# The end of the third neighbour sum and the experts in one block of a two-layer graph network

### What does this kernel compute?

```python
# N = 6250 nodes, E = 100000 edges sorted by dst, D = 512, 16 experts
def _L1_gnn_ref(x, edge_index, num_nodes, alpha, W, b):
    agg = jax.ops.segment_sum(x[src], dst, num_segments=num_nodes)
    deg = jax.ops.segment_sum(jnp.ones_like(dst, dtype=x.dtype), dst, num_segments=num_nodes)
    agg = agg / jnp.maximum(deg, 1.0)[:, None]
    return x + alpha * (agg @ W.T + b)

def _L1_ffn_ref(x, switch_w, switch_b, expert_w, expert_b):
    probs = softmax(xf @ switch_w.T + switch_b)
    route_probs, routes = jnp.max(probs, -1), jnp.argmax(probs, -1)
    oh = jax.nn.one_hot(routes, E, dtype=jnp.int32)
    pos = jnp.take_along_axis(jnp.cumsum(oh, axis=0), routes[:, None], axis=1)[:, 0] - 1
    capacity = int(1.2 * N / E)                        # 468 rows of an expert
    buf = jnp.zeros((E, capacity, D)).at[routes, pos].set(xf)
    y = jnp.einsum('ecd,efd->ecf', buf, expert_w) + expert_b[:, None, :]
    gathered = y[routes, jnp.minimum(pos, capacity - 1)]
    return jnp.where((pos < capacity)[:, None], gathered, xf) * route_probs[:, None]

# x = x + _L1_gnn_ref(_layernorm(x), ...);  x = x + _L1_ffn_ref(_layernorm(x), ...)
```

### What was edited?

The bodies written out behind the loop end with tile 46 (group 6, place 4), and what follows is written as a sequence of its own on each engine. In it the last two tiles' sums and products come first, then the rest of group 5's logits, then group 6's norm, turns and logits, with the turns of group 6 going by turns into two buffers (`pX` and `pT`), and group 6's token values are made ahead of its map. The expert stage has no barrier and no block of its own: its tiles lie where the sum's memory was, the weights of experts 0 and 1 are loaded when the sums no longer need that memory, and expert 0's weights are turned between the turns of group 6. TensorE loads the next unit's entry behind the eighth of the 14 products of a visit, not after the unit; it no longer waits for `added` in each visit, and VectorE has that wait ahead of `oh`. The bias, in three bf16 parts, lies on three partitions and is added by one product instead of three.

```diff
                     enter(i)
                     body(i)
                 leave()
-                for i in range(G - 1, G + 2):
-                    body(i)
+                body(G - 1, range(G - 2))
 
...
+                def gather(e, m):
+                    n, at = sizes[m], e * ET + m
+                    nc.gpsimd.indirect_dma_start(er[0:n, e % 2, m, :], None, x3_rows,
+                                                 bass.IndirectOffsetOnAxis(ap=index[0:n, 0, at:at + 1], axis=0)).then_inc(er_in[e % 2][m], 16)
+
+                for k in range(G):
+                    pool.wait_ge(o_out[k], (G - 2) * 16)
+                    pool.wait_ge(x3_out[k], G * 16)
+                pool.wait_ge(s["tok_out"], G * 16)
+                pool.wait_ge(s["indexed"], 1)
+                for e in range(2):
+                    for m in range(ET):
+                        gather(e, m)
+                for k in range(G):
+                    pool.wait_ge(o_out[k], G * 16)
+                for f, e, m, n in experts:
+                    pool.wait_ge(es["y"], f + 1)
+                    nc.gpsimd.indirect_dma_start(out, bass.IndirectOffsetOnAxis(ap=index[0:n, 1, f:f + 1], axis=0), ye[0:n, m, :], None,
+                                                 bounds_check=N - 1, oob_is_err=False).then_inc(e_out[m], 16)
+                    if e + 2 < NX:
+                        gather(e + 2, m)
+                for m in range(ET):
+                    pool.wait_ge(e_out[m], NX * 16)
...
+
+                def load_weights(e):
+                    sp.dma_start(we[:, e % 2, :, :], expert_w[e].rearrange("(m p) d -> p m d", p=P)).then_inc(ew_in[e % 2], 16)
+
+                def load_bias(e):
+                    sp.dma_start(be[:, e % 2, :], expert_b[e].partition_broadcast(P)).then_inc(eb_in[e % 2], 16)
+
+                load(G - 1, G - 1)
+                keep(G - 1, G - 4)
+                finish(G - 3, G - 2)
+                keep(G - 1, G - 3)
+                finish(G - 3, G - 1)
                 for k in range(G):
-                    sp.wait_ge(x3_out[k], G * 16)
-                    sp.wait_ge(o_out[k], G * 16)
+                    sp.wait_ge(o_out[k], (G - 2) * 16)
+                sp.wait_ge(s["rows_ready"], CQ + NT)
+                for e in range(2):
+                    load_weights(e)
+                    load_bias(e)
+                keep(G - 1, G - 2)
+                keep(G - 1, G - 1)
+                place(G - 2, None)
+                place(G - 1, None)
+                for i in range(G - 2, G):
+                    for k in range(G):
+                        finish(i, k)
+                for e in range(2, NX):
+                    sp.wait_ge(es["wT_ps"], (e - 1) * DK)
+                    load_weights(e)
+                    sp.wait_ge(es["biased"], (e - 1) * ET)
+                    load_bias(e)
...
             def _(pe):
@@ -1757,7 +1850,6 @@
                         with pe.Fori(0, tiles):
                             v = count(pe, at_visit, CN * NT)
                             wait_alone(pe, s["oh_ready"], v + 1, s["fence_pe"])
-                            wait_alone(pe, s["added"], v + 1, s["fence_pe"])
                             to = v % 2
                             for c in range(Q):
...
                                         start=(c == 0 and m == 0), stop=(c == Q - 1 and m == 1))
+                                if c == Q // 2 and m == 1:
+                                    load_ahead(ahead_unit, unit(pe, u + 1))
                             last.then_inc(s["mm_done"], 1)
                             pe.reg_mov(at_visit, v + 1)
                         pe.reg_mov(at_unit, u + 1)
-                        load_ahead(ahead_unit, unit(pe, u + 1))
                     if not isinstance(T, int) or T + 1 < NT:
                         load_ahead(ahead_tile, tile_units(pe, T + 1))
 
@@ -1787,16 +1880,16 @@
                     wait_alone(pe, s["x3"], T + FREE, s["fence_pe"])
                     for c in range(DK):
                         nc.tensor.matmul(pW[:], aT[:, k % 2, c, :], wgT[:, c, :], start=(c == 0), stop=False)
-                    for m in range(3):
-                        last = nc.tensor.matmul(pW[:], tri[0:1, 1, :], bg3[0:1, m, :], start=False, stop=(m == 2))
-                    last.then_inc(s["conv"], 1)
+                    nc.tensor.matmul(pW[:], tri[0:3, 1, :], bg3[:], start=False, stop=True).then_inc(s["conv"], 1)
...
                 def turn(i, k):
                     T = i * G + k
                     wait_alone(pe, s["xf"], T + 1, s["fence_pe"])
-                    wait_alone(pe, s["xT"], T + FREE, s["fence_pe"])
+                    two = isinstance(i, int) and i == G - 1 and k > 0
+                    wait_alone(pe, s["xT"], T + FREE - int(two), s["fence_pe"])
+                    into, _ = turned_rows(i, k)
                     for c in range(DK):
-                        last = nc.tensor.transpose(pX[:, c, :], xf[:, k % 2, c * P:(c + 1) * P], ident[:])
+                        last = nc.tensor.transpose(into[:, c, :], xf[:, k % 2, c * P:(c + 1) * P], ident[:])
                     last.then_inc(s["xT_ps"], 1)
...
+                sums(G - 1, G - 1)
+                turn_sums(G - 1, G - 2)
+                convolve(G - 1, G - 3)
+                turn_sums(G - 1, G - 1)
+                convolve(G - 1, G - 2)
+                convolve(G - 1, G - 1)
+                logits(G - 2, 3)
+                for k in range(4, G):
+                    turn(G - 2, k)
+                    logits(G - 2, k)
+                turn_weights(0, 0)
+                turn_weights(0, 1)
+                turn(G - 1, 0)
+                cumulate(G - 2, None)
+                for k in range(1, G):
+                    turn(G - 1, k)
+                    if k in (4, 5):
+                        turn_weights(0, k - 2)
+                    logits(G - 1, k - 1)
+                fill(G - 2, None)
+                logits(G - 1, G - 1)
+                cumulate(G - 1, None)
+                fill(G - 1, None)
+                turn_rows(*experts[0])
+                for f, e, m, n in experts:
+                    if f + 1 < len(experts):
+                        turn_rows(*experts[f + 1])
+                    if e + 1 < NX:
+                        turn_weights(e + 1, m)
+                    product(f, e, m, n)
 
...
+                scale(G - 1, G - 2)
+                sums_out(G - 1, G - 2)
+                residual(G - 1, G - 2)
+                scale(G - 1, G - 1)
+                sums_out(G - 1, G - 1)
+                residual(G - 1, G - 1)
+                finish(G - 3, G - 2)
+                finish(G - 3, G - 1)
+                norm(G - 2, 5)
+                turn(G - 2, 4)
+                norm(G - 2, 6)
+                turn(G - 2, 5)
+                turn(G - 2, 6)
+                copy_weights(0, 0)
+                copy_weights(0, 1)
+                stats(G - 1, None)
+                norm(G - 1, 0)
+                norm(G - 1, 1)
+                turn(G - 1, 0)
+                routes(G - 2, None)
+                for k in range(1, G):
+                    turn(G - 1, k)
+                    if k in (4, 5):
+                        copy_weights(0, k - 2)
+                    if k + 1 < G:
+                        norm(G - 1, k + 1)
+                routes(G - 1, None)
+                for i in range(G - 2, G):
+                    for k in range(G):
+                        finish(i, k)
+                norm_rows(*experts[0])
+                norm_rows(*experts[1])
+                copy_rows(*experts[0])
+                for f, e, m, n in experts:
...
-                for m in range(3):
-                    own.step(nc.vector.tensor_copy(bg3[0:1, m, :], res[0:1, 0, :]))
+                dve.wait_ge(s["const"], 1)
...
+                own.step(nc.vector.tensor_copy(bg3[:], res[0:3, 0, :]))
+                own.step(nc.vector.tensor_tensor(res[0:3, 0, :], res[0:3, 0, :], bg3[:], ALU.subtract))
+                own.step(nc.vector.tensor_scalar(bg3[:], bg3[:], third_one[:, 0:1], None, ALU.mult))
+                for m in range(1, 3):
+                    own.step(nc.vector.tensor_copy(bgp[:, 0, :], res[0:3, 0, :]))
                     if m < 2:
-                        own.step(nc.vector.tensor_tensor(res[0:1, 0, :], res[0:1, 0, :], bg3[0:1, m, :], ALU.subtract))
+                        own.step(nc.vector.tensor_tensor(res[0:3, 0, :], res[0:3, 0, :], bgp[:, 0, :], ALU.subtract))
+                    own.step(nc.vector.tensor_scalar(bgp[:, 1, :], bgp[:, 0, :], third_one[:, m:m + 1], None, ALU.mult))
+                    own.step(nc.vector.tensor_tensor(bg3[:], bg3[:], bgp[:, 1, :], ALU.add))
                 dve.sem_inc(s["bg3"], 1)
-                dve.wait_ge(s["const"], 1)
...
                 def add_pending(v):
 
                     wait_alone(dve, s["mm_done"], v + 4, s["fence_dve"])
-                    wait_alone(dve, s["added"], v + 1, s["fence_dve"])
```

(141 more changed lines are left out.)

176 lines of the change are left out of this document (32 added, 144 removed).

### Where does the old version spend its time?

One profiled execution on the slowest core, in us unless ns is written; L12 is line 12 of the kernel. 1 busy time (PEld: TensorE's weight loads), 2 busy tenths in 40 slices (PEclk: granted clock), 3 DMA queues, 4 the chain that ended last, 5 costly groups with the idle time before them and its releaser, 6 DMA issues. The chain is left out here.

```text
span 5522.6 us, 57890 instructions
## 1 busy us (share of the span) xinstructions
PE 3081.0 (56%) x16427; PEld 2150.1 (39%) x16428; DVE 1949.7 (35%) x3559; ACT 1045.6 (19%) x1671; POOL 2163.7 (39%) x2185
## 2 busy tenths in 40 slices
PE   8610003552000211118999999995766677766679
PEld 7600003552000100016778777783223323322367
DVE  7400005889200000003444545443222333233256
ACT  2200002560000000002233333231001111111244
POOL 0177771000577777770000000003555555555144
PEclk9955556785555555558999999997888888888789
DMA  2200001120100000002222222224555565565355
GB/s 85 38 9 9 8 5 28 47 80 0 27 3 3 3 7 3 7 7 74 84 100 88 90 83 100 90 85 139 174 174 166 175 187 175 179 183 162 101 189 153
DMA packets 249383, 458.28 MB, mean 83 GB/s; under 512 B 93498, under 2 KB 115114, under 8 KB 249150
## 3 DMA queue, kind: packets, MB, share of 16 engines
q0 software_dynamic: 112384, 235.97, 16.6%
q1 hardware_dynamic: 136766, 219.40, 12.2%
HBM read 388.49 MB, written 73.25 MB: 84 GB/s over the span
## 5 line engine op out<-in xcount | busy, mean ns | idle before, releaser
L1665 POOL DMA_INDIRECT rows<-xn_rows,srcT x784 | 743.3, 948 | 603.7 <-DVEq L1942 354.4
L117 POOL DMA_INDIRECT msg_c<-hid_rows,srcT x784 | 811.6, 1035 | 258.8 <-issue 248.6
L1764 PE MATMUL pV<-rows,oh 128*128 x2240 | 619.3, 429 | 305.2 <-issue 228.4
L1092 PE MATMUL pG<-parts,los 128*128 128x200 bf16 x1920 | 253.3, 288 | 503.1 <-issue 418.6
L117 POOL DMA_INDIRECT msg_b<-hid_rows,srcT x464 | 472.0, 1017 | 150.8 <-issue 145.0
L1651 POOL IOTA bases<- 128x49 f32 x1 | 0.2, 178 | 1309.7 <-POOLq L336 1309.7
L1327 PE MATMUL acc<-wd,hT 128*128 128x512 f32 x1617 | 433.5, 411 | 130.1 <-issue 127.7
L1764 PEld LDWEIGHTS pV<-rows,oh 128*128 x2240 | 237.4, 107 | 676.0 <-issue 508.0
L1302 PE MATMUL pG<-xT,wgu_hi 128*128 128x512 f32 (+1 forms) x1232 | 376.2, 385 | 124.0 <-issue 80.4
L1302 PE MATMUL pU<-xT,wgu_hi 128*128 128x512 f32 (+1 forms) x1232 | 372.6, 382 | 123.7 <-issue 65.2
L1092 PEld LDWEIGHTS pG<-parts,los 128*128 128x128 bf16 x1920 | 199.7, 113 | 551.9 <-issue 447.6
(11 more groups left out here) (361 smaller groups left out, 4658.8 us busy)
## 6 DMA issues: line engine op xcount, KB each, us to landing
wd<-wd_rows SPq DMA_DIRECT2D x154, 512.0 KB
we<-in_L_ffn_expert_w SPq DMA_DIRECT2D x16, 1024.0 KB
msg_c<-hid_rows,srcT POOLq DMA_INDIRECT x784
x_rows<-xr SPq DMA_DIRECT2D x49, 256.0 KB
xn_rows<-pair SPq DMA_DIRECT2D x49, 256.0 KB
rows<-xn_rows,srcT POOLq DMA_INDIRECT x784
res<-x_rows SPq DMA_DIRECT2D x49, 256.0 KB
x_rows<-agg SPq DMA_DIRECT2D x49, 256.0 KB
```

The lines of the kernel that those rows point to most:

```text
L117: nc.gpsimd.indirect_dma_start(msg[:, c, :], None, table, bass.IndirectOffsetOnAxis(ap=srcT[:, c:c + 1], axis=0)).then_inc(landed[u % 2], 16)
L1092: last = nc.tensor.matmul(into, los[:, g % 2, b, k * P:(k + 1) * P], parts[:, j, b].rearrange("p f h -> p (f h)"), start=(b == 0 and j == ...
L1665: nc.gpsimd.indirect_dma_start(rows[:, u % RING, c, :], None, xn2_rows, bass.IndirectOffsetOnAxis(ap=srcT[:, u * Q + c:u * Q + c + 1], axi ...
L1764: last = nc.tensor.matmul(pV[:, ds(to, 1), :].rearrange("p a d -> p (a d)"), oh[:, ds(to, 1), c, :].rearrange("p a d -> p (a d)"), rows[:, ...
```

### How fast was the old version?

| what | value |
|---|---|
| median of 3 runs | 5531.99 us (5521.39 to 5532.98) |
| the profiled execution's own time | 5524.31 us |
| its span | 5522.6 us |
| mean granted clock of TensorE | 0.76 |
| busy: PE, PEld, DVE, ACT, POOL | 56%, 39%, 35%, 19%, 39% |
| first visit of the third sum to the last | about 3790 to 5170 us |
| tail and passage | 5170 to 5284 us |
| experts | 5284 to 5523 us |
| PE busy in 5240:5260 us | 2.8 of 20 us |
| PE busy in 5300:5500 us | 200.0 of 200 us |

### What was expected?

It took no engine as full in the third sum, with GpSimd and the products waiting, and the experts as full on TensorE. 5532 - 25 (sum) - 30 (tail) = 5477 us, range 5435 to 5512.

### Did it help?

About level: a run takes 0.32% more time than it did.

The changed kernel took 5550.5 us (5541.4 to 5559.95), the kernel before 5532.81 us (5521.39 to 5544.45) on the same chip, with 20 runs of each. The ratio is 1.0032, with a 95% interval of 1.0025 to 1.0039: slower by 18 us, where 55 us less were forecast. The profiled execution's span is 5538.9 us, against 5522.6 us.

A forecast was written before the change was run, and what follows sets the result against it.

The forecast's parts named there:

- the saving in the sum: Third sum: moving the unit entry's load and dropping the wait may save 0.3 us on each of 160 visits, about 45 us.
- the 70 us that the forecast took off TensorE: Third sum: about 25 us from bias products plus about 45 us from entry and wait; a third to half counted, 25 us.
- The rival: Third sum: mid-visit loads cost about 0.7 us each, stores delay first rows; sum loses 110 us, 5587 us total; slower: 0.03.
- from the first gather to the first product: Passage to the experts: took 15 us, still needs about 13, as the output's last stores share the DMA.
- The moved wait: Third sum: the dropped wait, counted together with the unit entry, may save 0.3 us on each of 160 visits.
- The bias: Third sum: three products of 0.82 us per tile become one of about 0.3, about 25 us of TensorE time over 49 tiles.
- The tail: From the third sum's end to the experts: the new order and the passage together give about 30 us.
- The last tile's products: Tail: run back to back, they should end near 5186 instead of about 5201.
- the index comes 15.6 us sooner: Tail: the index was forecast near 5240 instead of 5255.75, 13 to 15 us earlier.
- the barrier and what lay at the block's start: Passage to the experts: gathers start at once after the index instead of 13.5 us later, removed whole.
- The experts: Expert stage: full on TensorE, keeps its time.

### Why was the prediction wrong?

**The main cause.** The change is slower because TensorE now loads the next unit's table entry behind the eighth of the 14 products of every visit. Put into the kernel before by itself, this edit made it 0.69% slower (0.43% to 0.94%), about 38 us; with the load put back behind the unit, the changed kernel was 0.24% faster than the kernel before instead of 0.32% slower. That eats the whole gain of the new tail.

**The step that failed** was the saving in the sum: "The unit entry and the dropped wait may save another 0.3 us on each of 160 visits, about 45 us". It took the 214.2 us in which the products wait at issue for time that the loads of the entry cause, which no row said, and it put the price of the load in its new place at nothing. That price was 75 us over the sum: the mean step from the eighth to the ninth product went from 0.29 to 0.75 us in 160 visits.

What the load's leaving gives back is less than it looks. Each load, with all that belongs to it, takes some 0.8 us of the queue, and 113 of them make 90 us behind the units. The time between visits did shrink by 63 us, close to the 70 us that the forecast took off TensorE. But two kernels traced on one chip, which differ by the place of the load and by the bias product, show what such a figure is made of: the time between visits shrank by the same 63 us there, but of TensorE's idle time before the visits' first products only 23 us less were spent at issue, and 46 us less in waits for VectorE's addition, which the stall within the visit had covered. The loss within the visits, 111 us, outweighs all of it: 75 us behind the eighth product and 37 us in the other steps, which stay unexplained (9 us between the two kernels on one chip).

Between the products the load is hidden only if the queue stands further ahead of them than the load takes, about 0.94 us with the register work around it. In the kernel after, the queue began the load 0.91 us before the eighth product started in the median of the visits, and 2.9 us before it at most. In the 100 visits in which the first eight products follow each other every 0.22 us (granted clock 1.0, the 2.4 GHz level) the step grew from 0.22 to 0.50 us in the median; in the 43 at 0.43 us a product (granted clock 0.5, the 1.2 GHz level) it stayed at 0.43 us, since there the queue was 1.9 us ahead. And most of the loss lies where the queue itself is slow: in 34 visits the load took 1.2 us of the queue or more, and their steps make 65 us together; in the 126 others the mean step is 0.44 us. (In 12 visits the step took over 2.5 us, 49 us together; ten of them are among the 34.) Loading per visit instead of per unit also makes it 161 loads instead of 113; no run separates the number of loads from their place.

**The rival was the outcome.** The prediction told this mechanism as its way to the other side, with 0.7 us for each of 160 visits, and gave it three chances in a hundred. As a mechanism it was nearly right (0.47 us a visit); its net, 85 us lost in the sum, was too high, as 48 us were lost, and its other half, stores that hold back the experts' first rows, did not come (13.8 us from the first gather to the first product, where 13 were forecast). A saving and a loss argued from the same unread interval deserved like chances. A count would have helped: one load per visit instead of one per unit, in the middle of products that followed each other every 0.3 us.

**The moved wait** was counted as a saving with the load. It costs: alone in the kernel before it made it 0.25% slower (0.11% to 0.40%), 14 us. TensorE is spared a wait, but VectorE must see its own addition finished before it may start the ones (`oh`, the matrix of the next visit). Where nothing else stands between, that step went from 0.25 to 0.57 us, while the step from the products to the addition, which lost the wait, went from 0.60 to 0.41 us. That the 14 us come of this is argued: TensorE's waiting for VectorE, for the ones or the addition, was 58.6 us before and 64.8 us with the wait moved, on different chips; and GpSimd's waiting for buffers that VectorE frees was 388.2 us with the wait moved alone, against 363.0 us on the same chip in the kernel with the new tail and bias and both the load and the wait as before.

**The bias.** Three products of 0.82 us became one of 0.39 us, 21 us of TensorE's time over 49 tiles where 25 were forecast. None of it was seen in the kernel's time: with the load and the waits put back the ratio was 0.9939 (0.9924 to 0.9953), and with the three bias products too it was 0.9932 (0.9904 to 0.996). The intervals leave room for a gain or a loss of nearly 20 us.

**The tail was right**, nearly term by term. The last tile's products end 18.5 us behind the last visit instead of 31.4 us, 13 us sooner (15 forecast); from the first of the last turns to the last logits it takes 20.9 us instead of 23.4, 2.5 us less (some 3 forecast, so that the forecast's own terms make 18 where it wrote 13 to 15); with both, the index comes 15.6 us sooner (13 to 15); the barrier and what lay at the block's start cost 12.6 us less (13.5); from the first gather to the first product 13.8 us are needed (13). So the stretch from the last visit to the first expert product went from 114.6 to 85.0 us, 29.6 us where 30 were forecast, and the new sequence with the three edits of the sum taken back made the kernel 0.68% faster. The experts kept their time, 235.9 us against 238.1 us.

**Sum.** Forecast: -25 - 30 = -55 us. In the two profiled executions: +48.4 - 29.6 - 2.2 - 0.3 = +16.3 us; in the medians +18 us.

### What carries over to other kernels?

Time in which an engine waits "at issue" is not time that a rearrangement of its queue gives back: name the instructions that stand in the gap, count them, and see whether the gap would be there without them. Work of the queue (a register load, a check, an address) costs little where the engine waits for others, and between products that follow without a gap it costs what it takes beyond the queue's lead over them: compare the two in the trace. A wait taken from one engine of a ring of engines and given to another is a trade, to be priced on both. And a change that bundles a well-read gain (30 us here, measured) with unread small ones is best taken apart: the tail with load and waits as they were is 0.61% faster than the kernel before.

### What did the runs show of the hardware that was not expected?

TensorE's queue has stretches in which nearly every register instruction takes 0.7 us instead of 0.02 to 0.3 us. This is the same load in the kernel after, in a quick stretch and in a slow one, of a visit in which TensorE stood 3.42 us behind the eighth product (start, duration, us, line, operation; weight loads left out):

```
4657.68 0.04 L1603 FUSED_REGOPS        4672.56 0.02 L1603 FUSED_REGOPS
4657.77 0.30 L1603 TENSOR_LOAD         4673.29 0.71 L1603 TENSOR_LOAD
4658.17 0.16 L1603 FUSED_REGOPS        4674.02 0.71 L1603 FUSED_REGOPS
4658.38 0.02 L1603 SEQ_ASSERT          4675.43 0.70 L1603 SEQ_ASSERT
4658.46 0.08 L1834 FUSED_REGOPS        4676.82 0.70 L1834 FUSED_REGOPS
4658.60 0.04 L1856 ALU_OP              4677.53 0.69 L1856 ALU_OP
```

In the quick one, the products already queued start every 0.22 us meanwhile (4657.71, 4657.93, 4658.14, 4658.36 and, the eighth of the visit, 4658.57), and the ninth follows at 4658.79 without a gap: there the load is just hidden. In the slow one none starts between 4672.39 and 4676.19. The kernel before has such stretches too (counted by register instructions of 0.6 to 0.8 us): about 195 us of TensorE's third sum against 235 us after, 99 and 137 us on VectorE. In TensorE's the gathers moved 209 and 207 GB/s, outside them 130 to 140 GB/s. That they come with dense gather traffic is shown; what slows the queues in them is not, and no run was made on it. They are where the load between the products cost most: its register work took 0.94 us of the queue in the median visit and 7.7 us at most.

How far the queue gets ahead can be read too. Each visit begins with a wait in the queue for its ones, and its register instructions for the products come every 0.15 us outside the slow stretches (eight of them from 4670.73 to 4671.79), so from that wait on the queue gains about 0.07 us on each product of 0.22 us, which makes some 0.5 us by the eighth (an estimate), and about 0.28 us on each product of 0.43 us, some 2 us by the eighth. At the load the lead was 0.5 us in the median of the visits at full clock and 1.9 us at half clock.

The Trainium skill, in "TensorE: Matmul & The Clock Gate", section "Architectural detail: the array is 16× 32×32, not 1× 128×128", gives TensorE a queue of 64 instructions. By that the products queued ahead could hide the load; in this case's trace the lead was 0.91 us in the median of 160 visits, four products of 0.22 us, and 2.9 us at most, some 13 products (an estimate), so that with one weight load to each the depth was not reached. In "DMA: Bandwidth & Descriptors", section "Latency and other measured facts", it gives about 600 ns as the floor of a `tensor_load`; here the median of 161 loads from on-chip memory was 304 ns, and 0.7 us in the slow stretches.

In the sum the granted clock of TensorE was 0.81 of full speed after and 0.84 before (3850 to 5110 us), so the gaps between products may have cost a little more than their own length; this was not taken apart.
